# Row maxima of a blocked attention: found, split and loaded per half quad with 24 reads of lead instead of 40, and a branch hint on TensorE's quad loop

### What does this kernel compute?

```python
q = (hidden_states @ Wq.T + bq).reshape(b, s, HEADS, HEAD_DIM) * SCALE
scores = jnp.einsum('bqhd,bkhd->bhqk', q, k)
probs = jax.nn.softmax(scores.astype(jnp.float32), axis=-1)
out = jnp.einsum('bhqk,bkhd->bqhd', probs, v).reshape(b, s, d)
attn = out @ Wo.T + bo
x = _layernorm(x + attn)
```

### What does the change do?

The maxima of a quad are ordered by half (the first 512 query rows first), and each half is joined, split, transposed, copied and loaded by itself. The lead is 24 double steps. The reduction negates by itself; VectorE only joins (a minimum), and GpSimd makes the two bf16 parts. GpSimd therefore has work for quads 14 and 15 too, ahead of the padding stores, and the second half's maxima are loaded in the quad itself. TensorE's quad loop is written with `hint_back_edge=True`.

```diff
 EARLY_IN, LATE_IN = 16 * 6, 16 * 11
-MAX_LEAD = MAXES + LEAD * MAX_PER_STEP
+MAX_LEAD = MAXES // 2 + LEAD * MAX_PER_STEP
 class Event:
...
 def max_of(d):
-    return d // (MAXES // PAIRS), d // HALVES % KT, d % HALVES
+    own, rest = divmod(d, MAXES // 2)
+    t, rest = divmod(rest, BT * HALVES)
+    return t, BT * own + rest // HALVES, rest % HALVES
 def score_pair(first, s):
...
 def first_pair(g):
-    return 2 - g % 3
+    return (MAX_LEAD + 1 - g) % 3
 def experts_of(entry):
...
         qk_in = landed("qk_in", "sp", 12, RING)
-        m_in = landed("m_in", "sp", GROUP, RING)
+        m_in = [landed(f"m_in{half}_", "sp", GROUP, RING) for half in range(HALVES)]
         v_staged = event("v_staged", "pool")
-        max_found, max_hi, max_known = (event(n, "dve") for n in ("max_found", "max_hi", "max_known"))
-        max_turned = event("max_turned", "pe")
+        max_found, max_hi, max_known = event("max_found", "dve"), event("max_hi", "pool"), event("max_known", "pool", HALVES * RING)
+        max_turned = event("max_turned", "pe", HALVES * RING)
         max_copied = event("max_copied", "act")
...
                             sp.dma_start(to, src).then_inc(qk_in[r].sem, 16)
-            def load_max(i, r):
-
-                sp.wait_ge(max_copied.sem, max_copied.done(i))
+            def load_max(i, r, half):
+
+                sp.wait_ge(max_copied.sem, max_copied.done(HALVES * i + half))
+                cols = slice(half * BLOCK, (half + 1) * BLOCK)
                 for h in range(GROUP):
...
                     at = u * TILE_ROWS + SPLIT_ROWS
-                    sp.dma_start(q_rows[r][at:at + MAX_ROWS, t, :],
-                                 max_rows[r][h:2 * GROUP:GROUP, :]).then_inc(m_in[r].sem, 16)
+                    sp.dma_start(q_rows[r][at:at + MAX_ROWS, t, cols],
+                                 max_rows[r][h:2 * GROUP:GROUP, cols]).then_inc(m_in[half][r].sem, 16)
             def attend(first, j, more=True, ahead=True):
...
                     load_quad(i + 2, (r + 2) % RING)
+                load_max(i, r, 1)
                 if more:
-                    load_max(i + 1, (r + 1) % RING)
+                    load_max(i + 1, (r + 1) % RING, 0)
             def load_x(g):
...
                 sp.wait_ge(stored.sem, stored.done(BLOCKS // SPLITS - 1))
-            load_max(0, 0)
+            load_max(0, 0, 0)
             attend(0, 0)
...
             attend(14, 0, ahead=False)
+            attend(15, 0, more=False, ahead=False)
             sp.wait_ge(av_done.sem, av_done.done(STEPS * QUADS - 1))
...
                                           "p (k h d) -> p k h d", h=GROUP, d=HD)).then_inc(v_staged.sem, 1)
-            def attend(first, j):
+            def part_max(i, r, half):
+                G = HALVES * i + half
+                own = slice(half * BT, (half + 1) * BT)
+                pool.wait_ge(max_found.sem, max_found.done(G))
+                pool.wait_ge(max_turned.sem, max_turned.reuse(G))
+                pool.sem_inc(waited[1], 1)
+                nc.gpsimd.tensor_copy(neg_max[r][:, own, 0, :], row_max[r][:, own, :]).then_inc(max_hi.sem, 1)
+                pool.wait_ge(max_hi.sem, max_hi.done(G))
+                nc.gpsimd.tensor_tensor(neg_max[r][:, own, 1, :], row_max[r][:, own, :], neg_max[r][:, own, 0, :],
+                                        ALU.subtract).then_inc(max_known.sem, 1)
+
+            def attend(first, j, more=True, ahead=True):
                 i, r, _ = quad(first, j)
-                pool.wait_ge(av_done.sem, STEPS * i + DEPTH)
-                stage_v(i + 2, (r + 2) % RING)
+                if ahead:
+                    pool.wait_ge(av_done.sem, STEPS * i + DEPTH)
+                    stage_v(i + 2, (r + 2) % RING)
+                part_max(i, r, 1)
+                if more:
+                    part_max(i + 1, (r + 1) % RING, 0)
             pool.wait_ge(v_ready.sem, v_ready.done(BLOCKS - 1))
...
             stage_v(1, 1)
+            part_max(0, 0, 0)
             attend(0, 0)
...
             attend(13, 0)
+            attend(14, 0, ahead=False)
+            attend(15, 0, more=False, ahead=False)
             for stored in split_out:
...
                 last.then_inc(max_scored.sem, 1)
-            def turn_max(i, r):
-                pe.wait_ge(max_known.sem, max_known.done(i))
-                for m in range(KT):
+            def turn_max(i, r, half):
+                pe.wait_ge(max_known.sem, max_known.done(HALVES * i + half))
+                for m in range(half * BT, (half + 1) * BT):
                     last = nc.tensor.transpose(turn_bank.bitcast(BF16)[0:2 * GROUP, m * P:(m + 1) * P],
...
                 before_r = (r + 2) % RING
-                pe.wait_ge(m_in[r].sem, m_in[r].done(fill))
                 pe.wait_ge(v_staged.sem, v_staged.done(i))
...
                     half, kt = divmod(a, KT)
+                    if kt == 0:
+                        pe.wait_ge(m_in[half][r].sem, m_in[half][r].done(fill))
                     for t in range(2):
...
                     if a == 2 and not begin:
-                        pe.wait_ge(max_copied.sem, max_copied.done(i))
+                        pe.wait_ge(max_copied.sem, max_copied.done(HALVES * i))
                         turn_output(HALVES * i - 1, 1)
+                    if a == KT - LEAD + 1:
+                        if not begin:
+                            pe.wait_ge(mixed_ready.sem, mixed_ready.done(HALVES * i - 1))
+                        turn_max(i, r, 1)
                     if a == KT + 2:
-                        if begin:
-                            pe.wait_ge(max_copied.sem, max_copied.done(i))
-                        else:
-                            pe.wait_ge(mixed_ready.sem, mixed_ready.done(HALVES * i - 1))
+                        pe.wait_ge(max_copied.sem, max_copied.done(HALVES * i + 1))
                         turn_output(HALVES * i, 0)
...
                         pe.wait_ge(mixed_ready.sem, mixed_ready.done(HALVES * i))
-                        turn_max(i + 1, (r + 1) % RING)
+                        turn_max(i + 1, (r + 1) % RING, 0)
             for ready in (q_ready, k_ready, v_ready):
...
             for g in range(MAX_LEAD):
-                if g == MAXES:
-                    turn_max(0, 0)
+                if g == MAXES // 2:
+                    turn_max(0, 0, 0)
                 if g >= 3:
...
             attend(0, 0, begin=True)
-            with pe.Fori(0, 4) as j:
+            with nc.Fori(0, 4, engines=[mybir.EngineType.PE], hint_back_edge=True) as j:
                 for first in (1, 2, 3):
...
                 split_pair(j, 2)
-            def copy_max(i, r, fill):
-                act.wait_ge(max_turned.sem, max_turned.done(i))
-                act.wait_ge(m_in[r].sem, m_in[r].reuse(fill))
-                copy(max_rows[r][:, :], turn_bank.bitcast(BF16)[0:2 * GROUP, :]).then_inc(max_copied.sem, 1)
+            def copy_max(i, r, fill, half):
+                cols = slice(half * BLOCK, (half + 1) * BLOCK)
+                act.wait_ge(max_turned.sem, max_turned.done(HALVES * i + half))
+                act.wait_ge(m_in[half][r].sem, m_in[half][r].reuse(fill))
+                copy(max_rows[r][:, cols], turn_bank.bitcast(BF16)[0:2 * GROUP, cols]).then_inc(max_copied.sem, 1)
             def take_output(H, half, A):
...
             def attend(first, j, begin=False, more=True):
-                i, _, _ = quad(first, j)
+                i, r, fill = quad(first, j)
                 _, r1, fill1 = quad(first + 1, j)
...
                         take_output(HALVES * i, 0, STEPS * i + KT - 1)
+                    if a == KT - LEAD + 1:
+                        copy_max(i, r, fill, 1)
                     if a == STEPS - LEAD + 1 and more:
-                        copy_max(i + 1, r1, fill1)
+                        copy_max(i + 1, r1, fill1, 0)
             for stored in split_out:
...
             act.wait_ge(ones_in, 2 * 16 * RING)
-            copy_max(0, 0, 0)
+            copy_max(0, 0, 0, 0)
             attend(0, 0, begin=True)
...
                 dve.wait_ge(max_scored.sem, max_scored.done(g))
-                nc.vector.tensor_reduce(half_max[r][:, m, 2 * t:2 * t + 2, half:half + 1], pairs[pair][:, :, :], AX.X, ALU.max)\
+                nc.vector.tensor_reduce(half_max[r][:, m, 2 * t:2 * t + 2, half:half + 1], pairs[pair][:, :, :], AX.X, ALU.max, negate=True)\
                     .then_inc(max_read.sem, 1)
-            def negate_max(i, r):
-
-                dve.wait_ge(max_read.sem, max_read.done(MAXES * i + MAXES - 1))
-                tt(row_max[r], half_max[r][:, :, :, 0], half_max[r][:, :, :, 1], ALU.max).then_inc(max_found.sem, 1)
-                dve.wait_ge(max_found.sem, max_found.done(i))
-                ts(neg_max[r][:, :, 0, :], row_max[r], -1.0, None, ALU.mult).then_inc(max_hi.sem, 1)
-                dve.wait_ge(max_hi.sem, max_hi.done(i))
```

(16 more changed lines are left out.)

### What does the profiler show before the change?

The page is one execution under the profiler, slowest core; times in us unless marked ns, Lnnn a source line. Parts: engine busy times, 40 slices in busy tenths (PEclk is TensorE's granted clock), DMA queues, the critical chain, the costliest instruction groups (busy, mean ns, idle before and its releaser), DMA issues.

```text
span 1556.3 us, 30173 instructions
## 1 busy us (share of the span) xinstructions
PE 1261.5 (81%) x9504; PEld 631.9 (41%) x9505; DVE 1068.2 (69%) x1987; ACT 846.9 (54%) x1348; POOL 348.6 (22%) x345
## 2 busy tenths in 40 slices
PE   6369999899899899997966089469997997799892
PEld 3012222222222222222235088435556533688861
DVE  7599999899799899996346034569997411344456
ACT  5028888788688788885963045342223533345441
POOL 5100000000000000010020734236660077344420
PEclk9559999999999999998995589769998799799996
DMA  5200000000000000049010112410000011122141
GB/s 182 82 22 13 15 18 23 22 22 22 22 20 16 10 22 21 22 104 253 18 55 3 53 49 58 139 65 1 0 0 1 0 52 49 50 58 59 57 123 68
DMA packets 54712, 72.70 MB, mean 47 GB/s; under 512 B 8428, under 2 KB 42220, under 8 KB 54104
## 3 DMA queue, kind: packets, MB, share of 16 engines
q1 hardware_dynamic: 45288, 50.12, 10.1%
q0 software_dynamic: 8464, 20.96, 4.9%
q10 hardware_dynamic: 864, 0.26, 0.1%
HBM read 41.66 MB, written 29.34 MB: 46 GB/s over the span
## 4 chain that ended last, share of the span: by engine, by line
PE 42%; issue 15%; DVE 12%; ACT 11%; POOL 10%; DMA 7%; SPq 1%; DVEq 1%; ACTq 1%; POOLq 0%
PE sums L760 12%; ACT xa L1080 9%; PE pair L782 6%; DVE arena L1250 6%; PE pair L730 6%; POOL sorted_rows L656 6%; DMA routed_outputs<-arena,home 5%; PE pair L905 4%; PE pair L961 4%; PE pair L916 2%; POOL arena L688 2%; PE pair L987 1%; PE turn L744 1%; PE pair L995 1%; ACT o_rows L1035 1%
## 5 line engine op out<-in xcount | busy, mean ns | idle before, releaser
L1250 DVE TENSOR_REDUCE arena<-pair 128x2 f32<-128x1024 f32 x512 | 606.8, 1219 | 80.7 <-PE pair L730 66.7
L1080 ACT ACTIVATE xa<-pair 128x1024 f32<-128x1024 f32 x512 | 520.2, 1022 | 140.5 <-PE pair L782 130.8
L760 PE MATMUL sums<-xa,arena 128*32 128x256 f32 x4096 | 332.9, 397 | 13.6 <-ACT o_rows L1035 9.4
L730 PE MATMUL pair<-arena 48*128 48x512 bf16 x1024 | 209.7, 408 | 58.8 <-DMA arena<-split_parts 20.5
L1142 ACT ACTIVATE arena<-pair,arena 128x128 f32<-128x128 f32 x440 | 125.8, 368 | 197.2 <-PE pair L905 197.2
L782 PE MATMUL pair<-arena 50*128 50x512 bf16 x1024 | 203.3, 394 | 22.2 <-DMA arena<-max_store 9.9
L760 PEld LDWEIGHTS sums<-xa,arena 128*32 128x32 f32 x4096 | 81.3, 108 | 162.3 <-issue 148.3
L905 PE MATMUL pair<-arena 128*128 128x128 f32 x880 | 128.6, 291 | 22.2 <-DVE arena L1464 17.0
L593 POOL COPY arena<-v_all 128x256 f32 (+1 forms) x16 | 6.3, 401 | 621.0 <-PE sums L760 621.0
L664 POOL DMA_INDIRECT routed_outputs<-arena,home x110 | 106.5, 968 | 163.7 <-DVE arena L1468 160.8
L782 PEld LDWEIGHTS pair<-arena 50*128 50x128 bf16 x1024 | 49.2, 93 | 228.6 <-issue 138.1
(11 more groups left out here) (198 smaller groups left out, 1303.4 us busy)
## 6 DMA issues: line engine op xcount, KB each, us to landing
arena<-sorted_rows SPq DMA_DIRECT2D x112, 64.5 KB
sorted_rows<-xb POOLq DMA_DIRECT2D x4, 1548.0 KB, 19.0
arena<-split_parts SPq DMA_DIRECT2D x64, 96.0 KB
arena<-routed_outputs SPq DMA_DIRECT2D x24, 256.0 KB, 3.3
w_s<-in_w SPq DMA_DIRECT2D x2, 2064.0 KB, 10.9
arena<-split_parts SPq DMA_DIRECT2D x64, 64.0 KB
w_s<-in_w SPq DMA_DIRECT2D x2, 2048.0 KB, 16.0
split_parts<-xa SPq DMA_DIRECT2D x8, 384.0 KB, 3.6
```

The source lines that it names most:

```text
L730: last = mm(pairs[pair][:, u, :], q_rows[r][at, t, m * P:(m + 1) * P], k_rows[r][at, t, half * BLOCK:(half + 1) * BLOCK], start=True, stop ...
L760: last = mm(sums_bank[VPAD * h:VPAD * (h + 1), cols], v_quad[r][:, kt, h, :], probs[:, (2 * a + t) % 4, u, cols], start=kt == 0 and part = ...
L1080: nc.scalar.activation(probs[:, (2 * a + t) % 4, :, :].rearrange("p u n -> p (u n)"), pairs[score_pair(first, 2 * a + t)][:, :, :].rearran ...
L1250: nc.vector.tensor_reduce(half_max[r][:, m, 2 * t:2 * t + 2, half:half + 1], pairs[pair][:, :, :], AX.X, ALU.max)\
```

### What were the times without the change?

| what | value |
|---|---|
| median of 3 runs | 1561.39 us (1561.05 to 1561.77) |
| profiled execution, its own time | 1558.1 us |
| its span | 1556.3 us |
| busy in the span | TensorE 1261.5 us, VectorE 1068.2, ScalarE 846.9, GpSimd 348.6 |
| first and last stretch of reads | VectorE from 55.86 us; last join of maxima at 752.32 us |
| last weighing of values | about 796.9 us |
| GpSimd's first residual additions (L644) | start at 800.12 us |
| VectorE's first sum with the residual (L1361) | starts at 805.85 us |

### Did it help?

The edit saved 2.4% of the run time.

| | before | after |
|---|---|---|
| median | 1561.22 us (4 runs, 1560.90 to 1561.77) | 1524.33 us (4 runs, 1522.18 to 1528.41) |
| ratio after/before | | 0.9764 (95% interval 0.9751 to 0.9777) |
| profiled execution, its span | 1558.1, 1556.3 us | 1524.9, 1522.9 us |

The account below looks back on a forecast made before the run. The prediction took VectorE to bound the attention's double steps that carry a maximum read. Its terms, -14 - 8 - 4 - 9 + 18 = -17 us, gave 1544 us, with 1528 to 1560 us in 8 of 10 cases.

Parts of the forecast that it names:

- The back edge: TensorE's quad loop, three edges of about 4.8 us, 14 us in all; 8 credited because VectorE has its own branch.
- The head: Prologue: 16 of 40 reads ahead go away, 18 us less; done later in double steps, 4 us more; net -14.
- Each quad: Fewer small VectorE operations and ScalarE's long copy halved, against a DMA per half quad: -0.3 us for 15 quads, -4.
- Quad 14: TensorE's 9.66 us wait for maxima: -12 as padding stores leave, +3 for maxima issued behind weight loads, net -9 us.
- The end: After quad 15: padding chain delays residual additions, or padding stores delay the second maxima; both overlap, +18 us.
- The way to a slower kernel: Hint gives nothing, half quads wait 1 us (+15), weights hold quad 14 10 us, padding costs 24: 1571 us; slower 0.14.

### Why was the prediction too small?

The main cause of the 33 us that the traces show is two gains of about the same size: 16 reads of maxima fewer ahead of the first exponential (18.9 us at the head), and no stall of TensorE at the three back edges of its quad loop (14.5 us). The former was forecast; the latter was credited at a bit over half, and that is the step that failed. Two further gains, 6.6 us in the plain quads and 12.3 us in quad 14, are about offset by 18.1 us lost at the end.

**The back edge, the failed step.** The prediction had the cost of the edges right, 4.8 us each and 14 in all. It then credited only 8 of the 14, since "VectorE has a branch of its own". With the hint put alone into the kernel before, the half quad with the first back edge took 21.74 us against a plain one of about 21.7, and the kernel 13.6 us less. VectorE's branch costs nothing visible: between its reads around the edge it stands still for 0.32 us at most in the changed kernel. That caution had no row behind it in the attention. The nearest evidence in the kernel before is an idle time of VectorE that comes back every 9 us in the expert loop:

```profile
931.04 0.43 DVE L1458 COPY arena<-w_s 128x516 f32 x1 [1.07 <-issue]
```

Taken as an estimate of its branch, it would have capped the loss at about 1 us per edge, and 11 of the 14 would have been the better credit. Taking the hint out of the changed kernel costs even more than the kernel before paid: 22.4 us in the trace, 21 us by the medians. There each edge has a stall of 3.0 to 3.3 us and, one pair of matmuls later, one of 2.0 to 2.5 us. With the loop moved 64 instructions on, the second stall went and the edges cost 16.1 us; so the loop began where a second block of instructions was needed right after the first. The Trainium skill, "Runtime: NRT & Kernel Launch", section "Instruction fetch mechanics", says that instructions come in blocks of 16 KiB and that a taken branch to one outside the window waits for its fetch; the trace agrees, with one packet of about 0.016 MB on the instruction queue within 0.4 us of the start of each stall. The packet takes about 1 us of the 3; what fills the rest the trace does not show. In the kernel before, 2.9 to 3.3 us of each edge's 4.8 us are the stall itself. The rest fits TensorE at half its clock (a granted clock of 0.50 for about 6 us, score pairs of 0.61 instead of 0.39 us), though no run separates the two.

**The head: right.** Forecast 18 us less and 4 us more for the same reads done later, net 14. Measured 18.9 less at the head, and 2.2 and about 0.5 us more in quads 14 and 15, net 16. With the lead put back to 40 reads and all else as changed, the kernel took 1538.95 us, 14.6 us more, and quad 1's first reciprocal came 17.8 us later, so about 1 of the 18.9 us is not the lead's. That run's total also holds a longer wait at quad 15 and an earlier first sum with the residual, which happen to offset each other in part; the 17.8 us of the trace are the evidence.

**Each quad: too small.** Forecast 0.3 us for each of 15 quads, measured 6.6 us over 12, 0.55 us each. It does not belong to the lead, as it stayed with a lead of 40, nor to the hint, as the plain quads kept their 42.4 us with the hint alone. That leaves the splitting and what came with it. VectorE joins with two operations of 0.17 us per quad, where it had three of 0.18 to 0.19 us, and TensorE waited for no maxima between quads 1 and 14; where the rest of the 0.55 us comes from no run shows.

**Quad 14: right in kind, too small.** Forecast 9 us, measured 12.3. The forecast gave back 3 us for maxima stuck behind the weight loads; the trace has no such wait. What held the maxima was the padding stores: before, they were under way at quad 14 and TensorE waited 9.66 us; after, they ran at quad 15 and it waited 7.35 us there; with all padding stores moved behind the attention it waited for no maxima, and quad 15 was 9.3 us shorter. At quad 14 before, 6.2 MB of weight loads were in flight too, and no run there took out one of the two. But in the changed kernel the same weight loads ran from about 667 to 690 us without a wait of TensorE over 0.3 us. So the cause is shown for quad 15 and inferred for quad 14.

**The end: right in size, by luck.** Forecast 18 us more, as one of two waits, since they overlap. Measured 9.8 us for the late maxima of quad 15 (0.5 of them reads), 7.4 us for residual additions that stand behind the padding chain, and 1.4 us up to the scatter, 18.6 in all. They did not overlap as forecast but added up, and each was about half of the 16 to 18 us thought. With the additions put ahead of the last two padding batches, the sum with the residual came 7.5 us after the last reciprocal instead of 15.0, and the kernel took 1518.68 us.

**Sum.** The forecast terms were -14, -8, -4, -9 and +18. Measured, in the same order, they were -16.2, -14.5, -6.6, -12.3 and +18.1, in all -31.5 us; the last -1.9 us lie behind the first scatter and were not traced to a cause. All four gains were undersized and the loss was not. The back edge is short by most, 6.5 of the 14.5 us that the sum lacks; quad 14 lacks 3.3, the plain quads 2.6 and the head 2.2. The way to a slower kernel that the prediction named, a hint that gives nothing and a wait of 1 us in each half quad, did not show. Its 1571 us do not follow from its terms either: with the head's 14 us kept, they give about 1580 us or more.

### What carries over to other kernels?

A stall of a loop's back edge in the trace ("issue" idle at the first instruction of the body, a transfer on the instruction queue in it, half clock behind it) was worth its whole cost in the period of this loop, half clock included; discount it only for a wait of another engine that a trace shows. Where a set of stores is moved to a later place, look for the small, urgent transfers that meet it there: here moving the padding stores only moved the 7 to 10 us wait of the maxima from one quad to the next. And a chain with waits inside it, such as GpSimd's padding batches, delays whatever is queued behind it, even where that is ready.

### What was new about the hardware?

- Where in the program a loop begins changes its back edge: 64 instructions put ahead of it took 6.3 us off three edges (22.4 to 16.1 us).
- With the hint, the instruction transfers still happen, but earlier: one packet starts at about 248 us, some 4 us ahead of the body's first matmul at 252.00 us. The timeline of TensorE has no stall at the edge and its granted clock stays at 1.00.
- TensorE waited 7.35 us at quad 15 for loads of 2 KB while padding stores of 1.5 MB each, issued by another engine, were in flight, although the two go through different DMA queues; without the stores in flight the same loads were in time.
